# Ranking routed tokens along partitions first, a third Toeplitz buffer, and Toeplitz loads issued by ScalarE

## Chip, cores and metric

One core of one Trainium2 chip. The metric is device time in microseconds (us), the median of the runs.

## The reference

The input x is (2, 4096, 512): 8192 tokens of 512 channels. What is computed, shortened:

```
xn  = layernorm(x)
# recurrent part: 16 states per channel, as one long causal convolution per channel
q   = 1 - sigmoid(delta) * sigmoid(alpha)
k   = sum over states of sigmoid(delta) * beta * q**t * gamma / 4
s   = causal_conv(xn, k) + xn * omega
# experts: each token goes to the 2 of 8 experts with the largest gate logits
logits = xn @ Wg.T + bg ;  w = softmax(top2(logits))
g   = silu(sum over the 2 experts e of w[e] * (xn @ We[e].T + be[e]))
out = x + s * g
```

## The kernel before

The 8192 tokens are 64 tiles of 128 tokens. Token number is tile times 128 plus partition. The program is written by hand for each engine, with semaphores between them; each engine runs its own list in order, so the order in the lists is the order of the work. There are three stages.

**Stage 1, loading** (to about 130 us). SyncE loads x tile by tile (`tiles`) and pieces of the expert weights (`chunks`), whose largest value VectorE finds. ScalarE and GpSimd normalize into `XN`, TensorE transposes and computes gate logits and the convolution's first 128 taps of each channel, which GpSimd adds omega to and writes to the DRAM tensor `kr`.

**Stage 2, the convolution** (about 130 to 366 us). The 512 channels are 64 groups of 8 (`NG`, `GC`), one *turn* each, numbered g. In turn g TensorE (`conv`, L1216) does: `v_turn(g+1)` (L1175), a transpose of the next group's powers; `within(g)` (L1205), 64 small products of the Toeplitz tile of the group with its inputs `Xg`, which signals `t_done`; `states(g+1)` (L1189), the state carried out of each block; `before(g)` (L1213), the product with `rhs` that adds what came before the block, which signals `s2_done`. The result is in one of two PSUM banks in turn, and ScalarE copies it back over XN (`s_back`, L613). ScalarE (`conv`, L635) does in each turn: from turn 32 on `high_part` (L632, a part of the expert weights in fp16), `v_out(g+1)` (L596), `power_copy(g+3)` (L602), sometimes `x_copy(g+2)` (L608), and `s_back(g)`. TensorE's `states(g+1)` waits for `v_out(g+1)`. VectorE does `carry(g)` (two scans L780 and `rhs`, L785), for which `before(g)` waits, and from turn 32 on `low_part`.

The input copies `Xg` are made by GpSimd (even groups) and ScalarE (odd groups) up to group `XD` = 20, and after that by VectorE, with every fourth by ScalarE.

*Toeplitz loads.* The tile of group g is loaded from `kr` by two DMAs, of 256 KB and 128 KB (`block`, L287 and L288), into a buffer `TT[b]`. SyncE issues them. Up to group 29 there are two buffers: a load waits for `t_done` of the group two before. From group 30 there are four. SyncE's in-order list also holds the stores of finished channel quarters to the DRAM tensor `s_rows` (`store_s`, L312, 512 KB each, 8 for each quarter of 16 turns), and the loads of expert weights (`half_expert`, L321, 512 KB, which wait for VectorE's `low_part`); they stand between the Toeplitz loads.

*Routing.* Meanwhile VectorE computes where each token goes. The two experts of a token make a pair, of which there are 28 (`NPAIR`). Tokens are sorted by pair, and each pair starts at a multiple of 128 slots. VectorE's work is cut into pieces, given out in the turns by `then` (L1008): each call is a `carry` and then the pieces. Turns 0 to 3: logits, the two experts, the pair number. Turn 4: `one_hot`, a bf16 table OH over (tile, pair). TensorE then multiplies OH by a matrix of ones, 4 products of 448 columns (`pairs`, after turns 5 and 6), which gives the count of each pair in each tile; VectorE copies the counts (L908, turns 6 and 7), scans them over the tiles (`running`, L915, turn 8), subtracts (`before_tile`, L921, turn 9), computes `slots` and `starts` of the pairs (turn 10) and adds them (`first_slot`, L955, turn 11). TensorE multiplies OH by a triangular matrix `tri16`, again 4 products of 448, for the rank among the partitions below; VectorE adds, multiplies by OH and reduces in `slot` (L976, L980, L982, once in each of turns 12 to 15). `table_rows` (turn 16) writes `SLOT` and signals `slot_ready`; `experts` is in turn 17. After `slot_ready` GpSimd scatters 64 times into the DRAM tensor `slot_table` (L443), which SyncE reads back at about turn 58.

**Stage 3, the experts** (about 366 us to the end). For each tile of 128 slots (80 of them here, in rounds of 4) GpSimd gathers the rows of x (L481) and of `s_rows` (L487), ScalarE normalizes (L668), TensorE transposes (L1268) and multiplies with the two experts' weights (L1277, L1281), VectorE and ScalarE combine, and GpSimd scatters the rows to the output (L499). A gather goes into one of four buffers, when the tile four before is done.

The constants and the Toeplitz issue, whose lines the profile names:

```
LG0 = 7                                    # L46: groups below 4*LG0 use TT[0] and TT[1]
XD = 20                                    # L49
def block(g, b, depth):                    # L284, SyncE
    need(sp, t_done, g - (depth - 1))
```

## Time and profile before

| | |
|---|---|
| median of 3 runs | 856.71 us (855.85 to 865.3) |
| the profiled execution | 857.53 us, span 855.4 us, mean granted TensorE clock 0.961 |
| TensorE busy | 745.2 us (87% of the span) |
| VectorE busy | 565.2 us (66%) |
| ScalarE busy | 452.7 us (53%) |
| GpSimd busy | 481.7 us (56%) |
| DMA | 130.94 MB, mean 153 GB/s; the 16 engines' mean busy share is 0.7 to 0.8 to 107 us, 0.2 to 0.4 from there to 192, 0.7 to 0.9 to 385, and about 0.3 after that |

Times are us from the start of the span. PE is TensorE, PEld its weight loads, DVE VectorE, ACT ScalarE, POOL GpSimd, SP SyncE; a q behind the name is the engine's queue, which issues DMAs and waits. L1213 is line 1213 of the kernel. "idle before <- X" is the time for which an engine stood still before the instruction, and what ended it. The rows used are shown further below.

### The profile page before, as it was taken

The page shows a single profiled execution, that of the slowest core. Times are in us where ns is not written, and L with a number is a line of the kernel's source. Part 1 is how long each engine was busy: PE and PEld are TensorE (multiplying, and loading weights), DVE is VectorE, ACT ScalarE, POOL GpSimd, SP SyncE. Part 2 cuts the span into 40 slices and gives each one's busy share as a digit, 9 for nine tenths or more (in the row PEclk, how much of TensorE's full clock was granted, in tenths as well). Part 3 has the DMA queues.
Part 4 walks back from the last instruction along what each step waited for, and adds up shares of the span by engine and source line. Part 5 has one row for each costly group of instructions (what it writes and reads, how often), then busy time and mean ns, then how long its engine had stood idle before and what let it go on. Part 6 is the DMA issues. An engine that isn't in the chain of part 4 may idle for free.

```text
span 855.4 us, 26367 instructions
## 1 busy us (share of the span) xinstructions
PE 745.2 (87%) x8592; PEld 411.3 (48%) x8593; DVE 565.2 (66%) x1098; ACT 452.7 (53%) x863; POOL 481.7 (56%) x784
## 2 busy tenths in 40 slices
PE   1888998778878867787999999999899999999894
PEld 0555665555545534433554444444445555455451
DVE  4886748895446654525777677676577777777574
ACT  2575874444345553554555555555465555655452
POOL 5555341115646541307666777776676776766765
PEclk9998998899999998988999999999999999999998
DMA  7887823447899999983333333333333333433320
GB/s 228 253 267 229 240 78 90 100 108 188 214 216 277 268 275 261 240 269 116 98 104 101 106 100 112 118 126 111 108 108 102 121 107 113 132 122 104 106 81 24
DMA packets 168052, 130.94 MB, mean 153 GB/s; under 512 B 47787, under 2 KB 146859, under 8 KB 167872
## 3 DMA queue, kind: packets, MB, share of 16 engines
q1 hardware_dynamic: 145760, 79.31, 35.5%
q0 software_dynamic: 22240, 50.91, 19.7%
q8 instruction: 36, 0.59, 0.3%
q14 instruction: 16, 0.13, 0.1%
HBM read 105.38 MB, written 38.93 MB: 169 GB/s over the span
## 4 chain that ended last, share of the span: by engine, by line
POOL 24%; issue 23%; PE 17%; DMA 14%; DVE 6%; SPq 5%; POOLq 4%; ACT 3%; DVEq 2%; ACTq 1%
POOL XN L481 7%; POOL R L487 6%; DMA Tb<-kr 5%; DMA RB<-kr 4%; PE bank L1277 4%; POOL out L499 4%; PE bank L1205 3%; POOL carrier L434 3%; PE bank L1281 2%; PE bank L1213 2%; DMA XN<-in_x,RB 2%; SPq L312 2%; SPq L287 2%; POOLq L399 2%; POOL RB L494 1%
## 5 line engine op out<-in xcount | busy, mean ns | idle before, releaser
L1277 PE MATMUL bank<-XN 128*128 x1280 | 334.2, 384 | 0.0
L1277 PEld LDWEIGHTS bank<-XN 128*128 128x128 f16 x1280 | 126.7, 99 | 136.7 <-issue 6.0
L1281 PE MATMUL bank<-XN 128*128 x640 | 192.3, 382 | 0.0
L1074 DVE SCALAR_TENSOR_TENSOR Xg<-bank,RT,Tb 128x512 f32<-128x512 f32 x80 | 60.1, 751 | 92.8 <-PE bank L1281 90.8
L682 ACT ACTIVATE Tb<-XN,RT 128x512 f32 x160 | 106.8, 714 | 24.0 <-issue 18.2
L487 POOL DMA_INDIRECT R<-s_rows,RB x83 | 92.8, 1118 | 45.6 <-issue 24.8
L481 POOL DMA_INDIRECT XN<-in_x,RB x83 | 87.1, 1050 | 52.2 <-issue 52.2
L499 POOL DMA_INDIRECT out<-R,RB x80 | 89.3, 1116 | 44.9 <-issue 44.9
L668 ACT ACTIVATE XN<-XN,RT 128x512 f32<-128x512 f32 x82 | 66.6, 812 | 77.1 <-DMA XN<-in_x,RB 76.9
L675 ACT ACTIVATE XN<-bank 128x512 f16<-128x512 f32 x81 | 48.3, 597 | 105.2 <-PE bank L1268 101.0
L613 ACT ACTIVATE XN<-bank 128x512 f32 (+1 forms) x64 | 38.2, 598 | 123.0 <-PE bank L1213 122.8
L1281 PEld LDWEIGHTS bank<-XN 128*128 128x128 f16 x640 | 63.2, 99 | 77.4 <-issue 3.3
L1213 PE MATMUL bank<-rhs,Rg 128*128 128x512 f32 x128 | 76.6, 682 | 12.7 <-DVE rhs L785 12.7
L443 POOL DMA_INDIRECT slot_table<-TOK,SLOT x64 | 65.6, 1025 | 18.3 <-issue 18.3
L1061 DVE SCALAR_TENSOR_TENSOR XN<-bank,XN 128x512 f16<-128x512 f32 x81 | 56.0, 692 | 25.1 <-ACT XN L675 19.3
L1067 DVE TENSOR_TENSOR Tb<-Tb 128x512 f32<-128x512 f32 x80 | 55.4, 692 | 23.3 <-ACT Tb L682 23.2
L1205 PE MATMUL bank<-Xg,Tb 128*32 128x64 f32 x2944 | 56.1, 231 | 16.5 <-DMA Tb<-kr 14.9
L1205 PEld LDWEIGHTS bank<-Xg,Tb 128*32 128x32 f32 x2944 | 47.9, 116 | 40.1 <-issue 19.0
L1268 PE MATMUL bank<-C,XN 128*128 128x128 f32 x324 | 50.9, 281 | 14.5 <-ACT XN L668 11.7
L1136 PE MATMUL bank<-C,XN 128*128 128x128 f32 x256 | 46.9, 313 | 18.9 <-ACT XN L550 12.4
L1080 DVE SCALAR_TENSOR_TENSOR Xg<-bank,RT,Xg 128x512 f32<-128x512 f32 x80 | 59.4, 742 | 0.1
L1090 DVE TENSOR_TENSOR R<-rhs,XN 128x512 f32<-128x512 f32 x80 | 55.4, 693 | 6.0
(158 smaller groups left out, 998.6 us busy)
## 6 DMA issues: line engine op xcount, KB each, us to landing
XN<-in_x SPq DMA_DIRECT2D x64, 256.0 KB, 4.4
s_rows<-XN SPq DMA_DIRECT2D x32, 512.0 KB, 6.0
Tb<-kr SPq DMA_DIRECT2D x46, 256.0 KB
R<-in_weT SPq DMA_DIRECT2D x16, 512.0 KB, 5.6
Tb<-kr SPq DMA_DIRECT2D x46, 128.0 KB
Rg<-in_weT SPq DMA_DIRECT2D x16, 256.0 KB, 3.5
CNT<-in_weT SPq DMA_DIRECT2D x16, 256.0 KB, 3.7
RB<-kr SPq DMA_DIRECT2D x9, 256.0 KB
```

Source lines behind the costliest of these rows:

```text
L443: nc.gpsimd.indirect_dma_start(out=table, out_offset=bass.IndirectOffsetOnAxis(ap=SLOT[:, t:t + 1], axis=0), in_=TOK[:, t], in_offset=None ...
L481: nc.gpsimd.indirect_dma_start(out=xg[b], out_offset=None, in_=x_rows, in_offset=bass.IndirectOffsetOnAxis(ap=gix[:, b, 0:1], axis=0), bou ...
L487: nc.gpsimd.indirect_dma_start(out=sg[b], out_offset=None, in_=s_dram, in_offset=bass.IndirectOffsetOnAxis(ap=gix[:, b, 1:2], axis=0), bou ...
L499: nc.gpsimd.indirect_dma_start(out=out_rows, out_offset=bass.IndirectOffsetOnAxis(ap=oix[:, b:b + 1], axis=0), in_=og[b], in_offset=None, ...
L668: nc.scalar.activation(xm[b % 2], xg[b], ACT.Identity, bias=TB[:, bass.ds(n, 1), 4], scale=TB[:, bass.ds(n, 1), 5]).then_inc(xm_ready, 1)
L682: last = nc.scalar.activation(to, BE[:, bass.ds(e, 1), :].rearrange("p o h -> p (o h)"), ACT.Copy, scale=TB[:, bass.ds(n, 1), f])
L1074: V_.scalar_tensor_tensor(out=tt[b], in0=bank[2 + b][:, :], scalar=TB[:, bass.ds(n, 1), 6], in1=ba[b], op0=ALU.mult, op1=ALU.add).then_inc ...
L1080: V_.scalar_tensor_tensor(out=tt[b], in0=bank[4 + b][:, :], scalar=TB[:, bass.ds(n, 1), 7], in1=tt[b], op0=ALU.mult, op1=ALU.add).then_inc ...
L1205: last = nc.tensor.matmul(bank[4 + k % 2][CT * h:CT * h + CT, c * NT:(c + 1) * NT], tile[:, c, CT * h:CT * h + CT], Xg[:, k % 2, c], start ...
L1213: nc.tensor.matmul(bank[4 + k % 2][:, :], Rg[:, k], rhs2[:, k % 2].rearrange("p d t -> p (d t)"), start=False, stop=True).then_inc(s2_done, 1)
L1277: nc.tensor.matmul(bank[y + b][:, :], xmT[b][:, 0, c * P:(c + 1) * P], W16[:, bass.ds(e, 1), f, c].rearrange("p o h -> p (o h)"), start=(c ...
L1281: last = nc.tensor.matmul(bank[y + b][:, :], xmT[b][:, 1, c * P:(c + 1) * P], W16[:, bass.ds(e, 1), 0, c].rearrange("p o h -> p (o h)"), s ...
```

## The change

Routing: OH is now laid out (pair, tile). VectorE scans it directly, over the tiles of each partition; no counts are made by TensorE. The last column of the scan (28 numbers per partition) goes to TensorE as `CUM` (bf16), which multiplies it by the ones (total of each pair) and by the triangular matrix (tokens of the pair on the partitions below), two products of 28 columns after turn 7. The slot of a token is thus its pair's start, plus the tokens of the pair on lower partitions, plus its rank along the tiles of its own partition. Within a pair, the tokens are ordered by partition first and by tile second; it was by tile first. `own_pair` multiplies the scan by OH (1792 elements), and `slot` is one reduction. The pieces now lie in turns 0 to 12, the pair list of the tiles in turn 15, and `XD` is 12.

Toeplitz: the buffers 0 to 2 are used in rotation from group 0 (up to `LG0*4` = 24), then four. The loads are issued by ScalarE, in `conv`, after `v_out`, `power_copy` and `x_copy`, and before `s_back(g)`: it waits for `t_done` of turn g and issues the load of group g+3 (g+4 in the four-buffer part). The first two groups are still loaded by SyncE. The conv turns 20 to 23 are written out on ScalarE, and from 24 on they are in hardware loops; before, the loops began at 20. SyncE's eight stores of the first quarter follow each other without loads between them. GpSimd clears the third buffer's empty quarter ahead of its input copies, and the fourth's after `slot_ready`. The buffers lie in one tensor `Q` in place of `CNT` and `RB`.

```diff
-LG0 = 7
+LG0 = 6
-XD = 20
+XD = 12
...
+        tab0 = Q[:, 0:NX * TF]
+        TT = [m.rearrange("p (c j) -> p c j", j=P) for m in (
+            Tb[:, 0].rearrange("p c j -> p (c j)"), Tb[:, 1].rearrange("p c j -> p (c j)"),
+            Q[:, 0:GC * P], Q[:, GC * P:2 * GC * P])]
+        OH = Q[:, GC * P:GC * P + NPAIR * NT // 2].bitcast(bf16).rearrange("p (r t) -> p r t", t=NT)
+        CUM = Q[:, 2 * GC * P + 16:2 * GC * P + 16 + NPAIR // 2].bitcast(bf16)
...
+        def toeplitz_in(eng, g, b):
+            eng.dma_start(TT[b][0:P // 2], kr_top[:, bass.ds(g * GC, GC), :]).then_inc(t_in[b], 16)
+            eng.dma_start(TT[b][P // 2:P, :, 0:P // 2], kr_low[:, bass.ds(g * GC, GC), :]).then_inc(t_in[b], 16)
...
@@ SyncE
             for g in range(2):
-                block(g, g, 2)
+                toeplitz_in(sp, g, g)
...
-            for g in range(2, GPQ):
-                block(g, g % 2, 2)
...
             def quarter(q, m, stored):
                 for r in range(2):
-                    blocks(m * 2 + (GPQ // 2 * q + r), r)
...
-            for g in range(GPQ, 2 * GPQ):
-                if g < LG0 * 4 + 2:
-                    block(g, g % 2, 2)
-                else:
-                    sp.wait_ge(t_zero, 1)
-                    block(g, g % 4, 32)
-                if g % 2:
-                    store_s(0, (g - GPQ) // 2)
+            for j in range(8):
+                store_s(0, j)
@@ GpSimd
+            pool.wait_ge(w_free, 4 * NE)
+            pool.wait_ge(s_tab, 16)
+            G_.memset(TT[2][:, :, P // 2:P], 0.0).then_inc(t_zero, 1)
             pool.wait_ge(xn_act, NT // 2)
             pool.wait_ge(xn_pool, NT // 2)
             for g in range(0, XD, 2):
                 x_copy(g)
             pool.wait_ge(slot_ready, 1)
-            for b in range(2, 4):
-                last = G_.memset(TT[b][:, :, P // 2:P], 0.0)
-            last.then_inc(t_zero, 1)
-            pool.wait_ge(s_tab, 16)
+            G_.memset(TT[3][:, :, P // 2:P], 0.0).then_inc(t_zero, 1)
@@ ScalarE
+            def toeplitz(g, b, freed):
+                act.wait_ge(t_done, freed + 1)
+                toeplitz_in(act, g, b)
...
                         x_copy(k % 2, g + 2)
+                    if isinstance(g, int) and g < LG0 * 4:
+                        toeplitz(g + 3, g % 3, g)
+                    elif left >= 4:
+                        toeplitz(g + 4, k, g)
                     s_back(k % 2, g)
+            for u in range(2):
+                act.wait_ge(ks_out[u], 16 * 8)
+            act.wait_ge(t_zero, 1)
+            toeplitz_in(act, 2, 2)
             conv(0)
...
-            looped(act, XD // 4, NG // 8, conv, peel=0)
+            for i in range(XD // 4, LG0):
+                conv(i)
+            act.wait_ge(t_zero, 2)
+            toeplitz_in(act, LG0 * 4 + 3, 3)
+            looped(act, LG0, NG // 8, conv, peel=0)
@@ VectorE
-            def count(c):
-                v.wait_ge(cnt_done, c + 1)
-                V_.tensor_copy(CNT[:, :, 16 * c:16 * c + 16],
-                               bank[7 - c % 2][:, 0:16 * NPAIR].rearrange("p (t r) -> p r t", r=NPAIR)
-                               ).then_inc(cnt_ev, 1)
-                v.drain()
             def running(h):
                 V_.tensor_tensor_scan(scan[:, h * HALF:(h + 1) * HALF], col(C_ONE).to_broadcast([P, HALF]),
-                                      counts[:, h * HALF:(h + 1) * HALF],
+                                      flat(OH)[:, h * HALF:(h + 1) * HALF],
                                       scan[:, HALF - 1:HALF] if h else 0.0, ALU.mult, ALU.add)
-            def before_tile():
-                V_.tensor_tensor(scan, scan, counts, ALU.subtract)
-                v.drain()
+            def cumulated():
+                V_.tensor_copy(CUM, SCAN[:, :, NT - 1]).then_inc(cum_ready, 1)
             def slots():
...
+                v.wait_ge(cum_done, 1)
+                V_.tensor_scalar(pr28[:, 0], bank[7][:, 0:NPAIR], P - 1.0, None, ALU.add)
+                V_.tensor_scalar(pr28[:, 6], bank[7][:, NPAIR:2 * NPAIR], -1.0, None, ALU.add)
+                V_.tensor_tensor(pr28[:, 7], bank[7][:, NPAIR:2 * NPAIR], SCAN[:, :, NT - 1], ALU.add)
+                v.drain()
+                V_.tensor_tensor(pr28[:, 0, 1:NPAIR], pr28[:, 0, 1:NPAIR], bank[7][:, 0:NPAIR - 1], ALU.subtract)
+                V_.tensor_tensor(pr28[:, 6, 1:NPAIR], pr28[:, 6, 1:NPAIR], pr28[:, 7, 0:NPAIR - 1], ALU.subtract)
...
-            def slot(c):
-                v.wait_ge(pre_done, c + 1)
-                V_.tensor_tensor(TMP, bank[7 - c % 2][:, 0:16 * NPAIR].rearrange("p (t r) -> p t r", r=NPAIR),
-                                 SCAN[:, :, 16 * c:16 * c + 16].rearrange("p r t -> p t r"), ALU.add
-                                 ).then_inc(pre_ev, 1)
-                v.drain()
-                V_.tensor_tensor(TMP, TMP, OH[:, 16 * c:16 * c + 16], ALU.mult)
-                v.drain()
-                V_.tensor_reduce(SLF[:, 16 * c:16 * c + 16], TMP, AX.X, ALU.add)
-                v.drain()
+            def own_pair():
+                V_.tensor_tensor(SCAN, SCAN, OH, ALU.mult)
+                v.drain()
+            def slot():
+                V_.tensor_reduce(SLF, SCAN.rearrange("p r t -> p t r"), AX.X, ALU.add)
+                v.drain()
...
             then((one_hot, 0), (one_hot, 1))
+            then((running, 0),)
+            then((running, 1), (cumulated,))
             then((weights,), (weight, 0), (weight, 1))
-            then((count, 0), (count, 1))
-            then((count, 2), (count, 3))
-            then((running, 0), (running, 1))
-            then((before_tile,))
             then((slots,), (starts,))
             then((first_slot,))
-            for c in range(4):
-                then((slot, c))
-            then((table_rows,))
+            then((own_pair,))
+            then((slot,), (table_rows,))
             then((experts,))
@@ TensorE
                 if isinstance(g, int) and g < LG0 * 4:
-                    tile = TT[k % 2]
-                    pe.wait_ge(t_in[k % 2], g // 2 * 32 + 32)
+                    tile = TT[g % 3]
+                    pe.wait_ge(t_in[g % 3], g // 3 * 32 + 32)
...
-                for c in {5: (0, 1), 6: (2, 3)}.get(g, ()):
-                    pe.wait_ge(oh_ready, 2)
-                    need(pe, cnt_ev, c - 1)
-                    pairs(c, ones16, cnt_done)
-                for c in {10: (0, 1), 13: (2,), 14: (3,)}.get(g, ()):
-                    pe.wait_ge(cnt_ev, 4)
-                    need(pe, pre_ev, c - 1)
-                    pairs(c, tri16, pre_done)
-                if g == 19:
+                if g == 7:
+                    pe.wait_ge(cum_ready, 1)
+                    nc.tensor.matmul(bank[7][:, 0:NPAIR], ones16[:], CUM, start=True, stop=True)
+                    nc.tensor.matmul(bank[7][:, NPAIR:2 * NPAIR], tri16[:], CUM, start=True, stop=True
+                                     ).then_inc(cum_done, 1)
+                if g == 14:
```

## Rows read from the trace of the kernel before

**Rows 1.** Windows: each engine's busy us (instructions), clock, DMA share, GB/s.

```profile
148.00:180.00 32.00, 25.22 (x671) 16.22 (x672) 28.67 (x59) 12.63 (x36) 4.62 (x4) 0.89 0.44 105
198.00:216.00 18.00, 14.63 (x423) 9.16 (x421) 8.48 (x25) 6.69 (x22) 11.09 (x12) 1.00 0.76 194
264.00:278.00 14.00, 11.89 (x361) 7.57 (x350) 8.76 (x19) 7.55 (x21) 7.25 (x8) 1.00 1.13 275
```

**Rows 2.** TensorE's waits: total us, times, longest, from 130, 200 and 250 us.

```profile
PE bank L1213 <- DVE rhs L785: 12.7, 11, 2.0
...
PE bank L1205 <- DMA Tb<-kr: 4.2, 6, 1.5
PE bank L1189 <- issue: 3.4, 4, 1.5
...
PE bank L1205 <- DMA Tb<-kr: 10.0, 6, 2.4
```

**Rows 3.** TensorE's timeline (start, us): L1213 of turns 12, 18, 32, 63.

```profile
179.52 1.13 PE L1213 MATMUL bank<-rhs,Rg 128*128 128x512 f32 x2 [1.39 <-DVE rhs L785]
201.22 1.13 PE L1213 MATMUL bank<-rhs,Rg 128*128 128x512 f32 x2
...
250.39 1.12 PE L1213 MATMUL bank<-rhs,Rg 128*128 128x512 f32 x2
...
365.23 1.12 PE L1213 MATMUL bank<-rhs,Rg 128*128 128x512 f32 x2
```

**Rows 4.** VectorE's timeline: routing instructions that go, and the last short one.

```profile
156.37 1.33 DVE L908 CAST CNT<-bank 128x448 bf16<-128x448 f32 x2
...
167.87 2.02 DVE L921 TENSOR_TENSOR RT<-RT,CNT 128x1792 f32<-128x1792 f32 x1
...
179.39 0.90 DVE L976 TENSOR_TENSOR RB<-bank,RT 128x448 f32<-128x448 f32 x1
180.38 0.62 DVE L980 TENSOR_TENSOR RB<-RB 128x448 f32<-128x448 f32 x1
181.08 0.62 DVE L982 TENSOR_REDUCE small<-RB 128x16 f32<-128x448 f32 x1
...
195.73 0.20 DVE L999 CAST SLOT<-small 128x64 int32<-128x64 f32 x1
```

**Rows 5.** ScalarE's timeline of one turn.

```profile
258.28 0.60 ACT L613 ACTIVATE XN<-bank 128x512 f32 x1 [1.71 <-PE bank L1213]
258.77 0.71 ACT L632 ACTIVATE XN<-R,scl 128x512 f32 x1
259.39 0.33 ACT L596 ACTIVATE V<-bank 128x64 f32<-128x64 f32 x2
...
261.38 0.60 ACT L613 ACTIVATE XN<-bank 128x512 f32 x1 [1.47 <-PE bank L1213]
```

**Rows 6.** SyncE's queue: issues of three Toeplitz pairs.

```profile
220.96 0.59 SPq L287 DMA_DIRECT2D Tb<-kr  x1
221.60 0.64 SPq L288 DMA_DIRECT2D Tb<-kr  x1
...
262.02 0.99 SPq L287 DMA_DIRECT2D RB<-kr  x1
263.21 0.80 SPq L288 DMA_DIRECT2D RB<-kr  x1
...
313.46 2.54 SPq L287 DMA_DIRECT2D Tb<-kr  x1
316.05 0.93 SPq L288 DMA_DIRECT2D Tb<-kr  x1
```

**Rows 7.** Waits, 400 to 600 us, and the gather's DMA issues (us to landing).

```profile
ACT XN L668 <- DMA XN<-in_x,RB: 41.0, 33, 2.2
PEld bank L1268 <- ACT XN L668: 9.9, 22, 1.1
...
XN<-in_x,RB POOLq DMA_INDIRECT x34, 3.4
```

60 lines of the change are left out of this document (19 added, 41 removed).

## The prediction

> **What bounds the kernel now.** I read the page first: 857.5 us with a span of 855.4, TensorE busy 87%, VectorE 66%, the DMA engines busy to 107 us and again from 192 to 385. Its slices show three stages: loading and normalizing (to 130 us), the 64 convolution turns (130 to 366), and the expert tiles. The change touches only the second, so I split that by the table of windows, the waits of TensorE and its timeline.
>
> [rows 1]: from 148 to 180 us VectorE works 28.67 of 32 us and the DMA engines are at 0.44. From 198 to 216 VectorE has half its time free, and TensorE 14.63 of 18. From 264 to 278 the DMA engines are full, at 275 GB/s. [rows 2] says the same from TensorE's side: up to 200 us it waits for VectorE's `rhs` (12.7 us), from then on for Toeplitz transfers (4.2 us up to 250, then 10.0 on the first two buffers alone). So the stage has three parts with three limits: VectorE's routing, the round trip of two Toeplitz buffers, and DMA volume. [rows 3] gives the pace, by the product of L1213, one per turn: turn 12 at 179.52, turn 18 at 201.22 (3.6 us a turn), turn 32 at 250.39 (3.5), turn 63 at 365.23 (3.7).
>
> **Routing on VectorE.** Removed are the four count copies (two such rows of 1.33, so 2.7), the subtraction over 1792 elements (2.02), and four times the slot sequence 0.90 + 0.62 + 0.62 (8.6) [rows 4]. Added: `own_pair`, 1792 elements with a bf16 operand, the kind of the subtraction, 2.02; one reduction over 1792 elements, strided. The trace has no such reduction: from below it is the same 2.02 (the contiguous one takes 0.62 for 448), from above four times the strided 0.90, 3.6. I take 2.02, since 0.90 also reads PSUM. Five short operations on 28 elements replace two, and the last counts are copied: 0.8 at the 0.20 of the last row. The two scans, `first_slot` and the weights stay. Net: 13.3 removed, 4.9 added, some 8.5 less.
>
> It isn't all time on the path. What was spread over turns 4 to 17 now fills turns 4 to 12. Up to turn 12, 4.7 us go out (counts and subtraction), but `own_pair`, the reduction, seven short steps of the table rows at 0.20 and the 0.8 come in: 6.2. So turn 12 comes 1.5 **later**, at 181.0 (3.1 if the reduction takes 3.6). Only from there the turns run free of routing, save the pair starts in turn 12 (2.9 us in that turn). `slot_ready` comes near 180 instead of 196, so the 64 scatters start some 16 us earlier; before, nobody on the path waited for them, so nothing is gained. TensorE's eight products of 448 columns become two of 28: they lay in turns where it waited for `rhs`, nothing gained either; the two new ones stand behind turn 7 and wait for the copy that VectorE makes in turn 6, earlier than `rhs` of turn 7, nothing lost.
>
> **Third buffer.** With two buffers a load goes out when turn g ends its Toeplitz product and must land before that of g+2. Two turns of 3.5 us hold that round trip. With three buffers it spreads over one turn more, and the limit becomes the loop TensorE to ScalarE to TensorE: in [rows 5] it takes 3.10 us from one L613 to the next with the weight part L632 in it; less its 0.62, that is 2.5. TensorE is busy 14.63/18 of turns of 3.6, so its own work is 2.9. I take 2.9 for turns 13 to 23.
>
> **Toeplitz loads on ScalarE.** Each turn gets two more instructions on its in-order queue, between `v_out` and `s_back`. ScalarE has issued no DMA here. SP's rows [rows 6] bound the pair: 0.59 + 0.64 at best, 0.99 + 0.80 inside a hardware loop, some 2.0 with the gap, 2.54 + 0.93 = 3.5 when SP's queue was full of stores. Below nothing isn't possible, since ScalarE was issuing none. Waiting behind it: `s_back`, then in turns 32 up the weight part, then `v_out` of the next turn but one, for which TensorE waits. The cover is the time from `t_done` to `s2_done`: ahead of L613 at 261.38 ScalarE is idle for 1.47 us [rows 5]. A pair of 1.3 (written-out turns, up to 23) fits, at no cost. In the hardware loops, from turn 24, I take 1.8: ScalarE's cycle is then 0.5 for L613 (0.49 from its start to the next), 0.33 for L596, about 0.2 for the power copy (estimated, half of L596's columns) and 1.8, with semaphores 3.1 a turn for turns 24 to 31, and with L632 some 3.6 from turn 32. That still lies under the 3.70 of before.
>
> **Turns 32 to 63** move 31 Toeplitz loads of 0.39 MB, nearly 8 MB of weights, 8.4 MB of stores and the 2 MB of biases, some 30 MB. At the 275 GB/s of the full window that is 110 us, against 114.8 measured. So what buffers can still give is 5 us at most, and ScalarE's 3.6 takes most of it. I take no change. SP loses the loads, so its eight first stores go out at once after turn 16 (4.2 MB) beside the Toeplitz loads; at 194 GB/s there is room. The first weights now load just behind them, early. The memset of the third buffer and its load come ahead of turn 0 on GpSimd and ScalarE, where both wait anyway for TensorE: nothing, at most 1.3.
>
> **Sum.** Turn 12 at 181.0, turn 13 at 183.9, eleven turns of 2.9 to turn 24 at 215.8, eight of 3.1 to turn 32 at 240.6: 9.8 us ahead of 250.39. Then no change, and the expert tiles as before. 857.5 - 9.8 = 847.7; the median of the runs shown, 856.7, is 0.8 under the profiled execution, so **847**.
>
> The Trainium skill, page DMA: Bandwidth & Descriptors, section "Issuing engines are not separate DMA queues", says that issuing from several engines saves only the sequencer's issue time. By that rule the queue switch alone would give nothing in turns 32 to 63, as in the sum.
>
> **Rivals.**
> *ScalarE's issue blocks (slower).* Place: between `v_out` and `s_back`, turns 32 to 59. For: SP's 3.5 us pair and 2.0 in the loop. Against: those 3.5 us came with 512 KB stores ahead on the same queue, and ScalarE's holds Toeplitz loads alone. ScalarE's cycle is 1.8 (everything else) plus the pair. Above 1.9 it exceeds 3.7 and costs; at a mean of 2.6 it is 4.4, and 28 turns lose 20 us: 867. At about 2.5 it crosses to slower by 1%. Chance 0.13. In a milder form, 2.0 to 2.2 us, it takes 3 to 8 us: 850 to 856, chance 0.16.
> *Transfers run better.* Loads no longer stand behind SP's waits for weights and stores. Turns 32 to 63 go to 110 us, or the free turns to 2.7: 840, chance 0.18. Against: the DMA engines are already full there.
> *The gathers get slower.* Slots are now ordered by partition first, so neighbouring rows of a tile lie 128 rows, or 256 KB, apart. From 400 to 600 us ScalarE waits for every gather of x (41.0 us, 33 times), which lands 3.4 us after its issue, and TensorE's load waits for ScalarE [rows 7]; the loop runs through four tiles, so each extra us of landing costs 0.25 us in each of some 80 tiles. Half a us more: +10, 857; one us, 867. Against: a tile still takes 128 rows of 2 KB at changing addresses, and DMA is at a third. Chance 0.09.
> The Trainium skill, page DMA: Bandwidth & Descriptors, section "Latency and other measured facts", states that copies with a row pitch at large powers of two fall in rate (207 GB/s at 512 KB, 103 at 4 MB). By it the landing would grow and this rival would hold, while no row here shows such a pitch.
> *The change doesn't do what it says.* If turns 13 to 31 keep 3.5 us (something other than the buffers holds them), 857 to 858. For: from 200 to 250 us 3.4 us of TensorE's idle time are put down to issue, not to a transfer [rows 2]. Chance 0.04.
>
> **Numbers.** The forecast, 844 to 852, has 0.40. The range for 8 in 10 takes in the better case and the milder ScalarE case and part of the slow ones: 838 to 863. About 1% is what a measurement can tell: under 848.1 is faster, over 865.3 slower. Faster: the better case and somewhat over half of the forecast, 0.42. Slower: two thirds of the blocking case and half of the gathers, 0.15. The rest, 0.43, within 1%.
>
> **What would show it.** L1213 of turn 12 near 181 and of turn 32 near 240; VectorE's L921 kind once, no count copies; waits of L1205 for DMA nearly gone before turn 32; pairs on ScalarE's queue of 1.3, then 1.8 us; turns 32 to 63 in 112 to 118 us; gathers landing in 3.4. It is wrong if ScalarE's pairs exceed 2.2, if turn 32 comes after 247, or if tiles take more than 5.8 us.

## The result, and where the time went

The median went from 860.55 us (855.85 to 865.3, 4 runs) to **848.71 us** (846.68 to 850.34, 4 runs): ratio **0.9881, 95% interval 0.9843 to 0.9919**. The change is faster by 1.2%. The profiled execution took 848.40 us, with a span of 846.6, against 857.53 and 855.4. The busy times on its page hardly differ from before (TensorE 746.2 us, VectorE 559.9, ScalarE 450.7, GpSimd 475.9).

The forecast of 847 lies beside that, but not because its steps held. By the product that ends a turn (L1213 before, L1201 after), in us from the start of the span:

| | turn 12 | turn 18 | turn 32 | turn 63 | turns 12 to 32 | 32 to 63 | after 63 |
|---|---|---|---|---|---|---|---|
| before [rows 3] | 179.5 | 201.2 | 250.4 | 365.2 | 70.9 | 114.8 | 490.2 |
| forecast | 181.0 | | 240.6 | 355.4 | 59.6 | 114.8 | as before |
| after | 183.2 | 204.1 | 253.8 | 357.5 | 70.7 | 103.7 | 489.1 |

The 8.8 us of span are +3.6 up to turn 12 (1.2 of them at turn 0 already, 134.1 against 132.9), -0.2 from there to turn 32, -11.1 from 32 to 63 and -1.1 after it. The gain lies entirely where the forecast had none, and where it had 11 us there is nothing.

Timeline of TensorE after the change (start, busy time, engine, line, operation, count), L1201 of turns 12, 18, 32 and 63; it answers to [rows 3]:

```profile
183.15 1.95 PE L1201 MATMUL bank<-rhs,Rg 128*128 128x512 f32 x2
204.12 1.22 PE L1201 MATMUL bank<-rhs,Rg 128*128 128x512 f32 x1
...
253.82 1.13 PE L1201 MATMUL bank<-rhs,Rg 128*128 128x512 f32 x2
...
357.54 2.08 PE L1201 MATMUL bank<-rhs,Rg 128*128 128x512 f32 x2
```

**Up to turn 12.** VectorE's timeline after the change:

```profile
172.51 2.02 DVE L968 TENSOR_TENSOR RT<-RT,Q 128x1792 f32<-128x1792 f32 x1
...
176.14 3.26 DVE L973 TENSOR_REDUCE small<-RT 128x64 f32<-128x1792 f32 x1
...
181.51 0.69 DVE L782 TENSOR_TENSOR rhs<-maskcq,SC 128x512 f32<-128x512 f32 x1
182.12 0.58 DVE L792 COPY Xg<-XN 128x512 f32<-128x512 f32 x1
```

`own_pair` (L968) takes the 2.02 of the forecast. The strided reduction (L973) takes 3.26, near the upper of the two bounds (2.02 and 3.6). The last line is one that no step of the forecast held, though it turns out to cost little: with `XD` = 12 the input copies of groups 12 to 19 have moved from GpSimd and ScalarE to VectorE, which makes three of every four. This one stands behind the reduction, seven rows of the table and a `carry`, and TensorE stands in front of it. TensorE's waits from 130 to 200 us (total us, times, longest):

```profile
PE bank L1177 <- DVE Xg L792: 5.2, 2, 3.8
PE bank L1177 <- issue: 4.7, 5, 1.8
PE bank L1201 <- DVE rhs L782: 3.8, 4, 2.4
```

The waits for `rhs`, 12.7 us in [rows 2], have gone to 3.8, and `Xg` and issue have taken their place. That TensorE waits for `Xg` at turn 12 doesn't make the copy the cause: `rhs` of that turn, ready only 0.5 us before it, was late as well (e2 below). From turn 0 to turn 12 the changed kernel takes 49.1 us (49.8 in e5), the kernel before 46.6, so routing costs 2.5 to 3.2 us there.

**Turns 12 to 32.** TensorE's waits from 200 to 250 us, and one place of its timeline:

```profile
PE bank L1193 <- issue: 6.7, 4, 2.3
...
PE bank L1193 <- DMA Tb<-kr: 0.2, 1, 0.2
```

```profile
212.38 0.86 PE L1193 MATMUL bank<-Xg,Tb 128*32 128x64 f32 x42
215.49 0.48 PE L1193 MATMUL bank<-Xg,Tb 128*32 128x64 f32 x19 [2.26 <-issue]
```

The third buffer did what it was made for: waits for the Toeplitz transfers of the buffers in `Tb` fell from 4.2 us to 0.2 (before, there was one more wait of 2.6 us, for a load into `RB`). TensorE now stops elsewhere, in the middle of the 64 products of `within` (L1193 is its line now, L1205 before): 42 are done, then 2.26 us pass in which nothing is waited for that the profile shows, then the others follow. These stalls hold 6.7 us. The windows from turn 12 to 18, 18 to 32 and 32 to 63 show a second cost. Before the change:

```profile
179.52:201.22 21.70, 15.80 (x500) 10.24 (x500) 17.73 (x43) 9.41 (x27) 6.34 (x8) 1.00 0.58 142
201.22:250.39 49.17, 39.14 (x1168) 24.88 (x1165) 20.85 (x55) 18.21 (x60) 29.11 (x31) 1.00 0.87 211
250.39:365.23 114.84, 87.59 (x2563) 54.82 (x2557) 66.46 (x146) 57.82 (x158) 46.38 (x58) 0.96 1.07 263
```

and after it (columns as in [rows 1]):

```profile
183.15:204.12 20.97, 17.65 (x505) 11.10 (x500) 8.98 (x27) 8.31 (x26) 14.12 (x15) 0.91 0.62 155
204.12:253.82 49.70, 40.78 (x1166) 25.64 (x1163) 20.73 (x54) 18.30 (x60) 27.87 (x32) 0.93 0.81 206
253.82:357.54 103.72, 83.31 (x2561) 52.65 (x2556) 67.67 (x147) 58.06 (x158) 34.17 (x45) 0.98 1.10 290
```

From turn 12 to 32 TensorE idles 12.2 us (3.3 + 8.9), against 15.9 before, but is busy for 58.4 instead of 54.9 with the same products: the granted clock is 0.91 and 0.93 where it was 1.00. Read in windows of 2 us, the clock is 0.50, the lower of its two levels (1.2 of 2.4 GHz), from 184 to 186, 204 to 206 and 228 to 230 us, and at 1.00 in most others. Ahead of each of the three TensorE had stood for a time: it is busy for none of the 2 us from 180 to 182, for 0.74 from 202 to 204 and for 0.92 from 226 to 228. It does not follow each such gap (0.44 from 220 to 222, and 1.00 after it), and the kernel before, with more idle time in all, stays at 1.00; what makes the difference is not shown. So 3.7 us less of idle time became 3.5 us more of busy time.

**Turns 32 to 63.** Idle time falls from 27.3 to 20.4 us (103.72 - 83.31), and busy time from 87.6 to 83.3, at a clock of 0.98 instead of 0.96. Before, TensorE waited for loads into the buffers of `RB` as well as for the 10.0 us of [rows 2], 19.2 us in all from 250 us on:

```profile
PE bank L1205 <- DMA RB<-kr: 9.2, 7, 2.6
```

Now only 1.2 us are left, and TensorE waits for ScalarE's `v_out` (`V`) instead, 16.8 us where it was 6.1. TensorE's waits from 250 to 360 us:

```profile
PE bank L1177 <- ACT V L576: 16.8, 28, 1.6
...
PE bank L1193 <- DMA Q<-kr: 1.2, 1, 1.2
```

The window from 306 to 334 us moves 335 GB/s:

```profile
306.00:334.00 28.00, 23.46 (x736) 14.73 (x731) 19.34 (x43) 16.06 (x44) 0.00 (x0) 1.00 1.14 335
```

The share is 1.14, hardly over the 1.13 at which [rows 1] moves 275. The trace before already had a window of that kind, 4 us long:

```profile
314.00:318.00 4.00, 3.42 (x104) 2.17 (x100) 2.53 (x7) 1.63 (x5) 0.00 (x0) 1.00 1.11 348
```

ScalarE's turn, to be laid beside [rows 5]:

```profile
284.34 0.60 ACT L598 ACTIVATE XN<-bank 128x512 f32 x1 [0.63 <-PE bank L1201]
284.83 0.71 ACT L617 ACTIVATE XN<-R,scl 128x512 f32 x1
285.44 0.33 ACT L576 ACTIVATE V<-bank 128x64 f32<-128x64 f32 x2
...
285.74 0.61 ACTq L211 DMA_DIRECT2D Q<-kr  x1
286.52 1.01 ACTq L212 DMA_DIRECT2D Q<-kr  x1
287.77 0.60 ACT L598 ACTIVATE XN<-bank 128x512 f32 x1 [1.81 <-PE bank L1201]
```

The pair takes 0.61 + 1.01 with 0.17 between. ScalarE still stands idle before the next `s_back` until L1201 is done, and so it does in all 31 turns from 253.82 to 357.54 us:

```profile
ACT XN L598 <- PE bank L1201: 42.9, 31, 3.2
```

The cover that the forecast named was wide enough, though in the turn shown the second DMA was issued only 0.24 us before `s_back` began.

**After turn 63.** The gathers land as in [rows 7]:

```profile
XN<-in_x,Q POOLq DMA_INDIRECT x35, 3.4
```

### The profile page after: what moved, and what is told of

Same layout as the page of the kernel before. It is cut to its first block, busy times and chain, and to the rows that moved or that the text cites. A ratio compares the mean times of both kernels' runs of the same rounds, so it can differ in the third digit from the quotient of the medians.

```text
span 846.6 us, 26428 instructions
## 1 busy us (share of the span) xinstructions
PE 746.2 (88%) x8586; PEld 411.3 (49%) x8587; DVE 559.9 (66%) x1093; ACT 450.7 (53%) x861; POOL 475.9 (56%) x780
## 4 chain that ended last, share of the span: by engine, by line
PE 25%; issue 24%; POOL 22%; DMA 8%; DVE 5%; ACT 4%; POOLq 4%; ACTq 3%; SPq 2%; DVEq 2%
PE bank L1256 8%; POOL XN L461 6%; POOL R L467 5%; PE bank L1201 5%; PE bank L1260 4%; POOL out L479 3%; PE bank L1193 3%; POOL carrier L414 2%; PE bank L1177 2%; DMA XN<-in_x,Q 2%; POOLq L379 2%; DMA Q<-kr 2%; DMA s_rows<-XN 1%; PE bank L1247 1%; SPq L302 1%
## 5 line engine op out<-in xcount | busy, mean ns | idle before, releaser
L467 POOL DMA_INDIRECT R<-s_rows,Q x83 | 93.2, 1123 | 47.3 <-issue 24.8
L461 POOL DMA_INDIRECT XN<-in_x,Q x83 | 86.5, 1042 | 51.9 <-issue 51.9
L479 POOL DMA_INDIRECT out<-R,Q x80 | 89.7, 1121 | 45.3 <-issue 45.3
L1201 PE MATMUL bank<-rhs,Rg 128*128 128x512 f32 x128 | 78.9, 701 | 3.8 <-DVE rhs L782 3.8
L1075 DVE TENSOR_TENSOR rhs<-rhs,R 128x512 f32<-128x512 f32 x80 | 54.9, 686 | 6.5 <-DMA R<-s_rows,Q 5.5
L1177 PE MATMUL bank<-Xg,V 128*32 128x64 f32 x1024 | 30.8, 232 | 31.6 <-ACT V L576 20.6
```

The lines of the kernel that those rows point to most:

```text
L461: nc.gpsimd.indirect_dma_start(out=xg[b], out_offset=None, in_=x_rows, in_offset=bass.IndirectOffsetOnAxis(ap=gix[:, b, 0:1], axis=0), bou ...
L467: nc.gpsimd.indirect_dma_start(out=sg[b], out_offset=None, in_=s_dram, in_offset=bass.IndirectOffsetOnAxis(ap=gix[:, b, 1:2], axis=0), bou ...
L479: nc.gpsimd.indirect_dma_start(out=out_rows, out_offset=bass.IndirectOffsetOnAxis(ap=oix[:, b:b + 1], axis=0), in_=og[b], in_offset=None, ...
L1201: nc.tensor.matmul(bank[4 + k % 2][:, :], Rg[:, k], rhs2[:, k % 2].rearrange("p d t -> p (d t)"), start=False, stop=True).then_inc(s2_done, 1)
```

## The experiments

Each kernel was run in five rounds beside the kernel before, on the same chip. There were three chips (e1 to e4, e5 to e8, e9 to e11), on which the kernel before took 858.13, 860.18 and 856.70 us, so the ratios are to be compared and not the medians. The turn columns come from one profiled execution each, which can lie off its median: that of e2 was the fastest of six, and that of e4 the slowest of twelve. "Turn n" is the start of the product with `rhs` of that turn in its profile. Edits are against the changed kernel unless it says otherwise, and are shortened, with `...` for what is left out.

| | ratio [95%] | median us | turn 12 | turn 18 | turn 32 | turn 63 | 32 to 63 | after 63 |
|---|---|---|---|---|---|---|---|---|
| changed, again (e5) | 0.9865 [0.9830, 0.9900] | 850.4 | 182.8 | 204.4 | 251.3 | 357.9 | 106.6 | 493.5 |
| stores spread (e1) | 0.9854 [0.9805, 0.9903] | 844.7 | 182.2 | 202.6 | 248.4 | 355.5 | 107.1 | 493.4 |
| XD = 20 (e2) | 0.9895 [0.9852, 0.9939] | 847.4 | 179.8 | 199.8 | 248.1 | 350.8 | 102.7 | 489.6 |
| loads on SyncE (e3) | 0.9931 [0.9902, 0.9960] | 851.5 | 182.3 | 202.4 | 249.5 | 360.2 | 110.7 | 492.9 |
| two buffers (e4) | 0.9926 [0.9894, 0.9958] | 852.5 | 182.5 | 205.7 | 258.7 | 363.9 | 105.2 | 491.2 |
| loops from turn 16 (e6) | 0.9888 [0.9848, 0.9928] | 850.6 | 181.6 | 202.3 | 246.3 | 353.4 | 107.2 | 495.3 |
| weight part later (e7) | 0.9858 [0.9816, 0.9900] | 849.8 | 182.0 | 203.1 | 252.9 | 359.5 | 106.6 | 491.1 |
| old routing, loads on ScalarE (e8) | 1.0004 [0.9966, 1.0042] | 861.8 | 179.4 | 200.9 | 260.6 | 366.2 | 105.6 | 492.4 |
| new routing alone (e9) | 0.9982 [0.9956, 1.0009] | 855.2 | 183.5 | 204.8 | 251.3 | 362.8 | 111.5 | 490.5 |
| loops, XD = 16, spread (e10) | 0.9870 [0.9829, 0.9911] | 846.3 | 183.7 | 205.2 | 248.2 | 354.3 | 106.1 | 491.6 |
| the same, weight part later (e11) | 0.9847 [0.9814, 0.9880] | 844.9 | 183.2 | 204.3 | 247.2 | 354.1 | 106.9 | 492.8 |

The last column ranges over 6 us in kernels that are alike from turn 63 on, and follows no edit. It is part of the noise on every total, so the turn columns say more about a step, and the ratios about the sum.

### The parts of the change, one left out at a time

**Loads back on SyncE (e3)**, three and four buffers kept, issued in SyncE's list between the stores and the weights, as before:

```diff
@@ SyncE
+            for n in range(2, GPQ * 2):
+                first(n)            # waits for t_done of group n - 3, then toeplitz_in(sp, ...)
+                if n > GPQ and n % 2:
+                    store_s(0, (n - GPQ) // 2)
...
@@ ScalarE, conv
-                    if isinstance(g, int) and g < LG0 * 4:
-                        toeplitz(g + 3, g % 3, g)
-                    elif left >= 4:
-                        toeplitz(g + 4, k, g)
...
```

> The changed kernel with the same buffers, but the Toeplitz loads back on SyncE's queue in their old places between stores and weight loads. Theory A (the gain of turns 32 to 63, 103.7 us against 114.8, is the queue's: loads no longer stand behind SyncE's waits and its 512 KB transfers): turns 32 to 63 take 111 to 116 us, kernel 855 to 861. Rival B (the gain comes from buffers, from the earlier scatters or from the earlier first stores): 103 to 107 us there, kernel 846 to 851. The burst after turn 16 is also gone here, so turn 32 may come up to 5 us earlier.

Turn 32 came at 249.5, turns 32 to 63 took 110.7 us, the ratio is 0.9931. TensorE's waits from 250 to 360 us:

```profile
PE bank L1207 <- DMA Tb<-kr: 8.0, 6, 1.9
PE bank L1207 <- DMA Q<-kr: 7.9, 6, 2.8
```

These are 16 us of DMA waits, of which the changed kernel has 1.2 (2.3 in e5). From turn 32 on this kernel has the same buffers and differs in who issues the loads, so that gives 4 to 7 us there (110.7 against 106.6 and 103.7). The stores of the first quarter are also spread here, so the closest partner is e1, where they are too: 107.1 against 110.7 in turns 32 to 63, 66.2 against 67.2 in turns 12 to 32, and ratios of 0.9854 and 0.9931. The stretch came out nearly as theory A has it, the total did not (851.5, for 855 to 861).

The traces show how late SyncE's loads are. From the last row of `within` of the turn that frees a buffer to the issue of the next load into it pass 5.8 us on average in e3 (3 to 9 us, loads of groups 36 to 63) and 5.9 us in the kernel before, but 0.35 us in the changed kernel (at most 1.05) and 0.40 in e5. An example from the kernel before is the pair at 313.46 in [rows 6], whose buffer was free at 305.64, when this ended:

```profile
304.53 1.11 PE L1205 MATMUL bank<-Xg,Tb 128*32 128x64 f32 x64 [1.53 <-DMA Tb<-kr]
```

With four buffers there are three turns, some 11 us, between the freeing of a buffer and its next use; on SyncE about half of that is gone before the load is issued.

**Two buffers up to turn 23 (e4)**, on ScalarE:

```diff
-                        toeplitz(g + 3, g % 3, g)
+                        toeplitz(g + 2, g % 2, g)
...
@@ TensorE
-                    tile = TT[g % 3]
+                    tile = TT[g % 2]
...
```

> The changed kernel with two Toeplitz buffers instead of three up to turn 23, loads on ScalarE. Theory A (the third buffer is what shortens the free turns): TensorE waits for Tb<-kr by 5 to 10 us between turns 12 and 26, turn 32 comes at 258 to 262, kernel 853 to 857. Rival B (the third buffer is worth little, since the free turns are held by issue and by the copies): waits under 3 us, turn 32 at 253 to 256, kernel 848 to 851.

Turns 12 to 32 took 76.2 us, against 70.7 and 68.5 in the two profiles of the changed kernel; from 200 to 250 us the waits are:

```profile
PE bank L1193 <- DMA Tb<-kr: 11.4, 4, 5.0
```

The third buffer is worth 5.5 to 7.7 us before turn 32 when ScalarE issues the loads and SyncE's eight stores go out at once. Turns 32 to 63 stay at 105.2. The ratio is 0.9926: about 0.5% of the gain is lost, as in e3.

**New routing alone (e9)**: the routing and `XD` = 12 of the change, loads on SyncE, two buffers up to group 29 as before.

```diff
-LG0 = 6
+LG0 = 7
...
@@ TensorE
-                    tile = TT[g % 3]
+                    tile = TT[g % 2]
...
```

> The routing part of the change alone (with XD = 12 and the copies it moves): SyncE issues the Toeplitz loads, with two buffers to turn 29 and then four, as before. Theory A (routing alone gives next to nothing, since turn 12 comes 3 us later and two buffers then hold the free turns): turn 12 at 182 to 183, turn 32 at 250 to 254, turns 32 to 63 in 111 to 116 us, kernel at 855 to 860. Rival B (taking 8.5 us of VectorE's work away is what gives the gain): turn 32 at 246 or earlier, kernel at 850 or less.

Ratio 0.9982, with 1 inside its interval. Turn 12 is 4.0 us later than before (1.7 of them at turn 0 already), turn 32 0.9 later. The routing by itself buys nothing that the ratio can tell; turns 12 to 32 took 67.8 us for 70.9 before, and turns 32 to 63 111.5 for 114.8, in one profile of each. What it gives is the place for the third buffer, since it needs neither the counts nor `RB`.

By the ratios, the third buffer gives 0.5% over e9 (e3), the queue 0.6% (e4) and both 1.0 to 1.2%, but these were measured on different chips, and the intervals of e3 and e4 still touch that of e9. The turns say more. With the loads on SyncE, TensorE's waits from 200 to 250 us are, in e9 with two buffers and in e3 with three:

```profile
PE bank L1202 <- DMA Tb<-kr: 8.8, 8, 2.9
```

```profile
PE bank L1207 <- issue: 5.0, 3, 2.1
PE bank L1177 <- issue: 2.3, 2, 1.7
PE bank L1207 <- DMA Tb<-kr: 1.7, 1, 1.7
```

The third buffer takes away 9.3 of 11.0 us of waits for loads (e9 has 2.2 more for `Q`), and 7.3 us of issue waits stand in their place, of which e9 has none: turns 12 to 32 take 67.2 us instead of 67.8. The queue alone, from e9 to e4, costs 8.4 us in turns 12 to 32 (76.2 against 67.8, with the stores in a burst there) and gives back 6.3 in turns 32 to 63. So neither part brings the gain by itself up to turn 63: the queue pays from turn 32 on, and the third buffer is what keeps it from costing as much before.

**Old routing, loads on ScalarE (e8)**: the kernel before, with its two buffers and its routing, stores spread as in e1.

```diff
@@ ScalarE, conv
+                    if isinstance(g, int) and g < LG0 * 4:
+                        toeplitz(g + 2, g % 2, g)
+                    elif left >= 4:
+                        toeplitz(g + 4, k, g)
...
```

> The kernel before with one part of the change alone: Toeplitz loads issued by ScalarE, with its two and then four buffers and its old routing; the first quarter's stores wait for turns 16 to 30 as they did in effect. Theory A (the queue gives the gain from turn 32 on and nothing ahead of it): turn 32 at 249 to 253 as before, turns 32 to 63 in 103 to 107 us, kernel at 849 to 852. Rival B (routing and its earlier scatters are needed for the gain, or ScalarE's issue costs where VectorE is busy): turn 32 later than 254 or turns 32 to 63 at 110 us or more, 856 to 862.

Ratio 1.0004. Turns 32 to 63 took 105.6 us, 9.2 less than before, but turn 32 came at 260.6, 10.2 later. From 200 to 262 us TensorE waits for transfers, and it stalls once for 3.7 us inside the products of `states` (ahead of 256.2, in turn 31, in the first pass of this kernel's loop):

```profile
PE bank L1216 <- DMA Tb<-kr: 6.6, 5, 2.7
```

Part of these 10 us belongs to my edit (where the four-buffer part begins ScalarE issues the first loads of two further buffers in one go, four DMAs in 2.7 us between its own pairs), so I read only the stretch after turn 32 from it.

Four leave-outs together: turns 32 to 63 take 110.7, 111.5 and 114.8 us in the three kernels with SyncE's loads, and 102.7 to 107.2 in the ten profiles with ScalarE's. TensorE's idle time in them is 25.4 to 27.3 against 17.3 to 24.0.

### Turn 12: where the copies are made

**XD = 20 (e2)**, copies of groups 12 to 19 back on GpSimd and ScalarE:

```diff
-XD = 12
+XD = 20
```

> The changed kernel with XD = 20: GpSimd and ScalarE make the input copies up to group 19, as before the change. Theory A (the copies for groups 12 and 13 stand behind the 3.26 us reduction and the table rows on VectorE, and TensorE waits 5.2 us for them): those waits vanish, turn 12 comes at 178 to 180 instead of 183.2, kernel at 843 to 846; the scatters start near 200 instead of 182. Rival B (VectorE's routing itself is the limit there, rhs of turn 12 is late in any case): the wait moves to rhs, turn 12 at 182 or later, 847 to 849.

Turn 12 came at 179.76, and the wait for `Xg` is gone:

```profile
179.76 1.45 PE L1201 MATMUL bank<-rhs,Rg 128*128 128x512 f32 x2 [3.43 <-DVE rhs L782]
```

That is 3.0 to 3.4 us ahead of the changed kernel, but not through the copies. This execution was as far ahead at turn 0 already (131.1, against 134.1 and 132.9), and from turn 0 to turn 12 it takes 48.6 us, where the changed kernel takes 49.1 and 49.8. The last turn before shows it best. L1201 of turn 11, in e2 and then in the changed kernel:

```profile
173.72 1.13 PE L1201 MATMUL bank<-rhs,Rg 128*128 128x512 f32 x2 [1.38 <-DVE rhs L782]
```

```profile
176.66 1.13 PE L1201 MATMUL bank<-rhs,Rg 128*128 128x512 f32 x2
```

From there to turn 12 e2 takes 6.0 us and the changed kernel 6.5 (6.3 in e5): the copies cost 0.3 to 0.5 us, and the 3.8 us of waiting for `Xg` have become 3.4 us of waiting for `rhs`, as rival B says. The total is no better either (0.9895, with an interval that holds both 0.9865 and 0.9881). XD = 16, in e10 and e11, agrees: turn 12 at 183.7 and 183.2, 49.1 and 48.6 us after turn 0, and TensorE waits 15.1 and 12.1 us for `rhs` from 130 to 200 us (11.0 in e2).

### The stalls inside the 64 products

**Stores spread (e1)**: each store of the first quarter waits for its turn, where the change issues all eight at once (15.74 us of issue from 196.21 on).

```diff
             for j in range(8):
+                sp.wait_ge(t_done, GPQ + 2 * j)
                 store_s(0, j)
```

> The changed kernel, but SyncE's eight stores of the first quarter wait for turns 16, 18, ... 30 instead of going out at once. Theory A (the burst of 4.2 MB starves TensorE's instruction supply: in the changed kernel 6.7 us of TensorE's idle time from 200 to 250 us are put down to issue, in the middle of the 64 small products): that idle falls to 3 us or less, turn 32 comes at 248 to 250 instead of 253.8, the kernel at 843 to 846. Rival B (the DMA volume has to go somewhere, the stores collide with weights and stores after turn 32): turn 32 earlier, but turns 32 to 63 longer by as much, 848 to 850.

The issue waits between 200 and 250 us went from 6.7 (6.6 in e5) to 4.6. Two stalls are gone, that behind the 42nd product (turn 21) and one of 1.61 us in turn 23; one of 0.78 is new in turn 27, and those of turns 18 and 24 are where they were:

```profile
201.91 0.55 PE L1194 MATMUL bank<-Xg,Tb 128*32 128x64 f32 x25 [2.02 <-issue]
...
221.64 0.53 PE L1194 MATMUL bank<-Xg,Tb 128*32 128x64 f32 x21 [1.75 <-issue]
```

Turns 12 to 32 took 66.2 us, against 70.7 and 68.5. The spread stores may be the reason, but e3, whose stores are spread too, has the stall of turn 21 again, with 1.71 us.

**The changed kernel again (e5)**, unchanged.

> The changed kernel once more, on the chip of the next three, as their measure. 846 to 850 us; turn 12 at 182 to 183, turn 32 at 252 to 255, turns 32 to 63 in 103 to 106 us.

```profile
203.69 0.55 PE L1193 MATMUL bank<-Xg,Tb 128*32 128x64 f32 x25 [2.15 <-issue]
...
215.15 0.48 PE L1193 MATMUL bank<-Xg,Tb 128*32 128x64 f32 x19 [2.06 <-issue]
```

The stalls lie at the same instructions as in the first profile (25 and 19 products before the end, the 19 also above). Where TensorE stops is tied to a place in the program; how long, and whether at all, differs.

**Loops from turn 16 (e6)**: the same turns, but held in hardware loops on TensorE, ScalarE and VectorE from turn 16 on, not from 24; the fourth buffer is used from group 15.

```diff
-LG0 = 6
+LG0 = 3
...
-            while g < 24:
+            while g < 16:
...
-            for i in range(LG0):
+            for i in range(4):
                 ...
-            looped(pe, LG0, NG // 4 - 1, conv, peel=0)
+            looped(pe, 4, NG // 4 - 1, conv, peel=0)
...
```

> The changed kernel with the written-out part shortened from 24 turns to 16 on TensorE, ScalarE and VectorE; the fourth buffer is in use from turn 12, and the hardware loops begin at turn 16. Theory A (the idle time put down to issue in the middle of the 64 small products is TensorE waiting for its own instructions in written-out code; in loops, turns 32 up, it does not occur): L1193 has next to no issue idle from 200 to 250 us, turns 18 to 32 take 43 to 45 us instead of 49.7, kernel at 843 to 845. Rival B (the idle time has another cause, such as the DMA traffic after turn 16, and comes in loops too): issue idle stays at 5 us or more, 847 to 850.

From turn 18 to 32 it took 44.0 us, against 49.7 and 46.9 in the two profiles of the changed kernel. From 200 to 250 us this is left in `within`, with 1.3 us in `states`:

```profile
PE bank L1193 <- issue: 2.3, 1, 2.3
```

The two stalls left lie ahead of 202 and 208 us, in turns 18 and 19, in the first pass of the loop; none follows up to 250 us. A queue named "instruction" in the table of DMA queues (packets, MB, share) changes with them. From 200 to 242 us, the changed kernel and then e6:

```profile
q8 instruction: 8, 0.13, 1.3%
```

```profile
q8 instruction: 2, 0.03, 0.3%
```

Eight transfers of 16 KB (0.13 MB in 8) become two. In the changed kernel they lie, to half a microsecond, at 200.5, 207.0, 213.0, 219.5, 223.5, 229.0, 233.0 and 239.0 us, and the five issue stalls of TensorE between 200 and 228 us each begin at most 2.2 us after one (at 201.4, 209.2, 213.2, 220.4 and 225.7). Behind those at 229.0, 233.0 and 239.0 there is none. The likely account is that written-out code is brought in by DMA while it runs, and that TensorE runs dry when that comes late; the coincidence in time, the fixed places and the loops speak for it. It is not shown: no run delays or removes such a transfer by itself, e6 moves the loops of three engines and the fourth buffer at once, and the kernel before has eight of these transfers in the same window, with only 4.2 us of issue waits from 200 to 250 us. The two kernels with two buffers up to turn 23 or beyond, e4 and e9, have none of these waits in `within`, behind 11.4 and 11.0 us of waits for loads. So the stalls come out where a load no longer holds TensorE back.

The 5 us ahead at turn 32 came to 4.5 at turn 63, but not to the total (0.9888): this profile has the longest time after turn 63.

### ScalarE's order, and all of it together

**Weight part later (e7)**: `high_part` behind `power_copy`, so that `v_out` comes sooner.

```diff
-                    if split:
-                        high_part(i - NG // 8, k)
...
+                    if split:
+                        high_part(i - NG // 8, k)
                     if isinstance(g, int) and g < LG0 * 4:
```

> The changed kernel with ScalarE's weight part (L617) moved behind the power copy, ahead of the Toeplitz issue, instead of ahead of v_out. Theory A (from turn 32 on the limit is the loop TensorE, s_back, weight part, v_out, states, at 3.24 us a turn): 0.62 us leaves the loop, turns fall to 2.7 to 3.0 us, turns 32 to 63 take 92 to 99 us, kernel at 838 to 844. Rival B (the DMA volume, 30 MB, is the limit at about 290 to 330 GB/s): turns stay at 3.1 or more and waits for weights or Toeplitz tiles appear, 846 to 850.

Turns 32 to 63: 106.6 us, no better than e5. The wait moved (16.8 us for `V` in the changed kernel):

```profile
PE bank L1177 <- DVE Xg L792: 10.0, 14, 2.6
PE bank L1177 <- ACT V L576: 5.7, 6, 3.5
```

VectorE's `low_part` waits for `high_part`, and the copy of `Xg` stands behind it in VectorE's list. The theory that ScalarE's order is the last limit falls: 11 us less of waiting for `V` are 10 more for `Xg`.

**Loops, XD = 16, stores spread (e10)**: the edits of e1 and e6, the fourth buffer's first load one turn later, and `XD` = 16.

> The changed kernel with three edits at once: XD = 16, hardware loops from turn 16 with the fourth buffer from turn 12, and the first quarter's stores spread over turns 16 to 30. Theory A (copies behind the reduction, and TensorE's instruction supply in written-out turns, each cost some 5 us up to turn 32, and what is gained there reaches the end): turn 12 at 178 to 180, turn 32 at 240 to 244, turns 32 to 63 in 103 to 107, kernel at 837 to 842. Rival B (an earlier turn 32 is given back later, as in the run with shorter written-out code, which had turn 32 at 246.3 and still 850.6): 844 to 850, with turns 32 to 63 at 108 or more or a longer expert stage.

Turns 18 to 32 in 43.0 us, 3.07 a turn (3.27 in e1, with the stores spread alone, and 3.14 in e6, with the loops alone). The clock is 1.00 from 200 to 250 us. Ratio 0.9870, and not the 837 to 842 us of theory A.

**The same with the weight part later (e11)**, and `low_part` one step later, behind the copy:

```diff
-                    low_part(e, k)
+                    if k:
+                        low_part(e, k - 1)
+                    elif e is not FIRST:
+                        low_part(e - 1, 3)
```

> The kernel of the run before, and in turns 32 up ScalarE's weight part behind the power copy, and VectorE's low part one turn later, behind the input copy. Theory A (in the run with the weight part moved alone, TensorE's wait went from v_out to VectorE's copies, 10.0 us, because the low part stood ahead of them): both waits go, turns fall to 2.8 to 3.0 us, turns 32 to 63 in 90 to 98 us, 5 to 10 us under the run before. Rival B (the low part one turn later holds up SyncE's weight loads, or DMA volume sets the pace): ScalarE waits for R<-in_weT by 5 us or more, turns 32 to 63 in 103 us or more.

0.9847. Undisturbed turns take 2.96 us, from one product to the next:

```profile
290.70 1.12 PE L1209 MATMUL bank<-rhs,Rg 128*128 128x512 f32 x2
293.66 1.12 PE L1209 MATMUL bank<-rhs,Rg 128*128 128x512 f32 x2
```

but the stretch is not shorter (106.9). Rival B shows: ScalarE now waits for the weights that SyncE loads (from 250 to 360 us), most likely because `low_part` frees their place later.

```profile
ACT XN L618 <- DMA R<-in_weT: 6.5, 4, 2.7
```

TensorE idles least in this kernel (17.3 us of turns 32 to 63) and is busy longest, 89.6 us at a clock of 0.92. The kernel has the lowest ratio of all, and its interval overlaps that of the change, as does e1's. No version here is shown to beat the change.

## The prediction, step by step

**What held.** `own_pair` at 2.02. The third buffer's effect on waits for transfers (4.2 to 0.2 us), though not on the time. ScalarE's pair at 1.3, then near 1.8 (0.61 + 1.01 with its gap), hidden by ScalarE's idle time from turn 32 on, where the rival of the blocking issue had its place, so that rival falls. The gathers: 3.4 before and after, so that rival falls too. By the rule of the Trainium skill on row pitches at large powers of two (page DMA: Bandwidth & Descriptors, section "Latency and other measured facts") a fall in rate was to be feared; its figures are for pitches of 512 KB and more, and the trace shows no slower landing. The prediction also took the order too simply: a pair has on average 64/28, or 2.3, tokens on a partition, so neighbouring rows of a tile lie a multiple of 256 KB apart, or on the next partition.

**Turn 12, mis-sized.** Forecast 1.5 later, measured 3.6. The reduction took 3.26 us, 1.2 over the value taken, the 2.02 of the subtraction; the upper bound, four times the strided 0.90, was the nearer row. That makes 2.7, and from turn 0 to turn 12 the delay is 2.5 us (3.2 in e5). The other 1.2 us of the 3.6 were there at turn 0 in this execution, and not in e5 (0.0). The copies that `XD` moved to VectorE had no step in the prediction, and cost at most 0.5 us.

**Turns 13 to 31, wrong.** The forecast of 2.9 and 3.1 a turn gave 240.6; the prediction called itself wrong if turn 32 came after 247, and it came at 253.8. The mechanism of the buffers was right, and e4 shows their worth. What failed is "the turns run free" and its reading of issue time. [rows 2] had 3.4 us of TensorE put down to issue, and the prediction gave it a rival of 0.04 and no term. With the transfer waits gone the issue waits grow to 6.7, with a lower clock behind some of them; e3 and e9 show the same exchange without ScalarE's issues. Why TensorE stops there is not shown. In loops and with the stores spread (e10) turns 18 to 32 take 3.07 each, close to what was forecast; written out, with the stores spread (e1), 3.27.

**Turns 32 to 63, wrong.** The sum said no change, since 30 MB at 275 GB/s fill 110 us. The 275 was not a ceiling: the changed kernel moves 290 over the whole stretch and 335 in 306 to 334 us, and the trace before moved 348 from 314 to 318. A busy share over 1 was read as saturation, but it is 1.1 at all three rates. [rows 2] names 10.0 us of waits for loads "on the first two buffers alone"; the other 9.2 us were left out, and with them the sign that 19.2 us stood before the loads of a stretch that was said to have 5 to give. The limit was the time that a load spends in SyncE's list and queue, behind stores and weights of 512 KB. ScalarE's 3.6 us a turn was too large as well: turns took 3.35. The prediction held the row for that ([rows 6], the pair of 3.5 us) and used it against ScalarE's queue, not for its own gain. The rival "transfers run better" named the right cause, with 0.18.

The Trainium skill, page DMA: Bandwidth & Descriptors, section "Issuing engines are not separate DMA queues", has a second issuing engine save only the sequencer's time for the issue. The runs show more for this kernel: with the same buffers, turns 32 to 63 take 110.7 us on SyncE's queue and 103.7 to 106.6 on ScalarE's, and what goes is TensorE's wait for landings. Two things lie in that. The load is issued sooner, since it isn't behind SyncE's waits for `low_part`, stores and weights: that is measured, 0.35 us after its buffer is free instead of 5.8. And its packets don't stand behind a store's; what that adds, no run here shows. On the second, the same page, section "Queues, rings and completion order", says that each DMA engine takes turns between the rows of different issuers, a packet at a time. The trace agrees as far as it goes, with two such queues at work from 260 to 357 us, where the kernel before had q1 alone (share of 16 engines last):

```profile
q1 hardware_dynamic: 19653, 17.61, 60.3%
q10 hardware_dynamic: 27996, 10.36, 48.4%
```

**The sum.** Two wrong steps, of +13.2 us at turn 32 and -11.1 behind it, cancelled, and with -1.1 from the time after turn 63 left 1.0. That was luck. A total that fits is no proof of its terms; the turn times are.

**What stays open.** Why the time after turn 63 lies between 489.1 and 495.3 us in kernels that are alike there; what stops TensorE in the middle of equal products, and how much of it is the burst of stores; what sets the clock back after some gaps and not after others; and what packets add to the gain of the earlier issue.

## What to carry to other kernels

Read every small "issue" wait of the bounding engine before you take another wait away: where it lies in the middle of a run of equal products, at the same place in each execution, look at the queue "instruction" too, and try a hardware loop. For a load that an engine waits for, measure the time from the freeing of its buffer to its issue: here it was 5.9 us in the trace before, of some 11 that four buffers allow, and could be read before anything was changed. Put such loads on a queue of their own, away from half-megabyte stores and from issues that wait for something else, and give them the buffers that this needs: here the new queue without the third buffer cost before turn 32 what it gave after it. Before you trust a stage to be bound by DMA, look for short windows of the same trace with a higher GB/s, and not at whether the busy share is 1.

## What the hardware showed unexpectedly

- At a DMA share of 1.13 the core moved 275 GB/s, at 1.14 335, at 1.11 348 and at 1.23 187 (350 to 354 us of the kernel before).
- A queue named "instruction" carries transfers of 16 KB, 8 of them in 42 us of written-out turns and 2 when the same turns are in loops, and TensorE stood still for up to 2.3 us at fixed places soon after five of the 8.
- A reduction of 1792 f32 elements read with a stride took 3.26 us, 1.8 ns per element, against 1.4 (0.62 for 448) for the contiguous one.
- Behind some gaps TensorE worked at a granted clock of 0.50 for 2 us and more (184 to 186, 204 to 206, 228 to 230 us), and over turns 12 to 32 its busy time grew by 3.5 us, of the 3.7 of idle time saved.
- ScalarE issued a pair of loads in 0.60 + 0.66 us where it was undisturbed, the same as SyncE's 0.59 + 0.64 in [rows 6].
